# Second layer's expert results added onto x in DRAM by indirect stores, and four small changes where stages meet

## The edit

For the second layer, ScalarE's queue writes x to the first 3125 rows of y2_d and the weights pw to w_d as the expert stage begins. Per 128 rows of a slot GpSimd gathers the 128 weights, VectorE multiplies the result by them, and the indirect store adds onto the rows of x (compute_op add); a slot's store waits for the slot before to have landed. At the end four transfers from DRAM to DRAM, two on each of two queues, copy y2_d to the output. Beside that: four edge columns fewer are sorted by indirect stores and four more by products (SCAT); the one-hot of edge types is made in parts of 64 columns inside the first gather stage, and VectorE's other preparations for that stage come before the end of the sort; the first combine group after the first expert stage has one tile rather than two; the last store of hx_d in the second layer goes in four parts; the destinations of the first two batches are loaded ahead of the second layer's weights; and the first layer's attention steps in the middle of its gather stage are cut in five parts each.

```diff
-SCAT = 154
+SCAT = 150
+TG = 64
...
-        groups = [range(0, 2)] + [range(a, min(a + 3, T)) for a in range(2, T, 3)]
+        groups = [range(0, 1)] + [range(a, min(a + 3, T)) for a in range(1, T, 3)]
...
+                parts = 4 if g == 2 * T - 1 else 1
                 for j in range(4):
                     sp.wait_ge(s_he[j], g + 1)
-                sp.dma_start(hx_v[t], hst[:, g % 2, :, :]).then_inc(s_hst[g % 2], 16)
+                    if (j + 1) * parts % 4 == 0:
+                        rs = slice(2 * (j + 1) - R // parts, 2 * (j + 1))
+                        sp.dma_start(hx_v[t, :, rs, :], hst[:, g % 2, rs, :]).then_inc(s_hst[g % 2], 16)
...
             def scatter(k):
                 pool.wait_ge(s_mo[k % 2], HEAD + n * SR + k // 2 + 1)
                 for a, u in enumerate(rows_of(k)):
-                    g.indirect_dma_start(y2_d, bass.IndirectOffsetOnAxis(desr[:, u:u + 1], axis=0), ysb[k % 2][:, a, :], None)\
+                    g.indirect_dma_start(y2_d, bass.IndirectOffsetOnAxis(desr[:, u:u + 1], axis=0), ysb[k % 2][:, a, :], None,
+                                         **(dict(compute_op=ALU.add) if n else {}))\
                         .then_inc(s_ys[k % 2], 16)
...
+            def weights(k):
+                for a, u in enumerate(rows_of(k)):
+                    c = 2 * (k % 2) + a
+                    g.indirect_dma_start(wrow[:, c:c + 1], None, w_d, bass.IndirectOffsetOnAxis(wdr[:, u:u + 1], axis=0))\
+                        .then_inc(s_wr[k % 2], 16)
...
+            pool.wait_ge(s_wd, 16)
+            for k in range(2):
+                weights(k)
+            pool.wait_ge(s_xin, 32)
             for k in range(SLOTS):
                 if k + 3 < SLOTS:
                     gather(k + 3)
+                if k:
+                    pool.wait_ge(s_ys[(k - 1) % 2], 16 * row_count(1, (k - 1) // 4, (k - 1) // 2 % 2, (k - 1) % 2))
                 scatter(k)
+                if k + 2 < SLOTS:
+                    weights(k + 2)
...
+        def final_rows(eng, half_):
+            rows = NODES // 4
+            for q in range(2 * half_, 2 * half_ + 2):
+                rs = slice(rows * q, NODES if q == 3 else rows * (q + 1))
+                eng.dma_start(out[rs], y2_d[rs]).then_inc(s_out, 16)
...
+            if n:
+                act.dma_start(y2_d[0:(T - 1) * P].rearrange("(t p) d -> p t d", p=P), x[:, 0:T - 1, :]).then_inc(s_xin, 16)
+                act.dma_start(y2_d[(T - 1) * P:NODES], x[0:LAST, T - 1, :]).then_inc(s_xin, 16)
+                act.wait_ge(s_pw, 1)
+                act.dma_start(w_d.rearrange("(m t p) a -> p m (t a)", m=2, p=P), pw[:, :, :],
+                              allow_slow_non_contiguous=True).then_inc(s_wd, 16)
...
+                summed.then_inc(s_yw, 1)
+                dve.wait_ge(s_wr[z], 16 * row_count(0, r, h, z))
+                dve.wait_ge(s_yw, 4 * r + 2 * h + z + 1)
+                for a in range(halves):
+                    last = v.tensor_scalar(ysb[z][:, a], ysb[z][:, a], wrow[:, 2 * z + a:2 * z + a + 1], None, ALU.mult)
+                last.then_inc(s_mo[z], 1)
...
-            for t in range(T):
-                dve.wait_ge(s_ch[t % 8], 16 * (t // 8 + 1 + (TI if t % 8 < U else 0)))
-                combine(dve, 1, t, yg[1][:, t % 8])
-            dve.wait_ge(s_cmbd, HEAD + (n + 1) * T)
...
+            sp.wait_ge(s_dls, 16)
+            for b in range(2):
+                load_destinations(b)
             gnn_weights_sp(sp, 1)
             hx_store(sp, 1)
...
             results_done(sp, 1)
-            for t in range(T):
-                rows = LAST if t == T - 1 else P
-                if t >= 8:
-                    sp.wait_ge(s_cmbd, HEAD + T + t - 8 + 1)
-                sp.dma_start(yg[1][0:rows, t % 8, :, :], y2_v[t, 0:rows]).then_inc(s_ch[t % 8], 16)
-            sp.wait_ge(s_out, 16 * T)
+            final_rows(sp, 0)
+            sp.wait_ge(s_out, 16 * 4)
...
-            for t in range(T):
-                act.wait_ge(s_cmbd, HEAD + T + t + 1)
...
+            results_done(act, 1)
+            final_rows(act, 1)
+            act.wait_ge(s_out, 16 * 4)
...
+            dve.wait_ge(s_par, 16 * 25)
+            dve.wait_ge(s_w0b, 16 * 2 * KC)
+            for k in range(KC):
+                last = v.tensor_scalar(wq0[:, k, :], wq0[:, k, :], gpre[:, k:k + 1], None, ALU.mult)
+                last.then_inc(s_vw, 1)
...
             dve.sem_inc(s_srt, 1)
-            v.tensor_tensor(toh, typ[:, :].unsqueeze(2).to_broadcast([128, COLS, R]),
-                            iota[:, 0:R].unsqueeze(1).to_broadcast([128, COLS, R]), ALU.is_equal).then_inc(s_toh, 1)
...
+            type_columns(0)
             gather_dve(dve, 0, ch)
```

More of the change, by code:

```diff
@@ L103, in gps_block @@
         y2_d = dram("y2_d", [2 * T * P + ROWS, D])
+        w_d = dram("w_d", [2 * T * P, 1])
         rec_d = dram("rec_d", [128 * COLS, 2])
@@ L158, in gps_block @@
         wo1 = wcat[:, :, 1536:2048].rearrange("p k (a d) -> p k a d", d=D)
+        wrow = wcat[:, 0, 0:4]
+        wdr = wcat[:, 0, 64:64 + UNITS].bitcast(I32)
         wc2 = tmpb[:, 2304:6400].rearrange("p (k n) -> p k n", k=KC)
@@ L352, in gps_block @@
         s_pp = sem("s_pp")
+        s_pw = sem("s_pw")
+        s_wd = sem("s_wd")
+        s_xin = sem("s_xin")
+        s_wr = [sem(f"s_wr{j}") for j in range(2)]
+        s_yw = sem("s_yw")
         s_mw1 = [sem(f"s_mw1{j}") for j in range(2)]
@@ L498, in hx_store, with extra_stores @@
                 g = n * T + t
+                parts = 4 if g == 2 * T - 1 else 1
                 for j in range(4):
                     sp.wait_ge(s_he[j], g + 1)
-                sp.dma_start(hx_v[t], hst[:, g % 2, :, :]).then_inc(s_hst[g % 2], 16)
+                    if (j + 1) * parts % 4 == 0:
+                        rs = slice(2 * (j + 1) - R // parts, 2 * (j + 1))
+                        sp.dma_start(hx_v[t, :, rs, :], hst[:, g % 2, rs, :]).then_inc(s_hst[g % 2], 16)
+        def extra_stores(n, z):
+            return (3 if n >= 1 and z == 1 else 0) + (3 if n == 2 and z == 0 else 0)
         def hx_done(eng, n):
             for z in range(2):
-                eng.wait_ge(s_hst[z], 16 * (((n + 1) * T + 1 - z) // 2 + (3 if n == 2 and z == (T - 1) % 2 else 0)))
+                eng.wait_ge(s_hst[z], 16 * (((n + 1) * T + 1 - z) // 2 + extra_stores(n, z)))
         H = [f0_w1.shape[2], f1_w1.shape[2]]
@@ L672, in moe_pool @@
             pool.wait_ge(s_dest, n + 1)
+            def weights(k):
[3 more added lines that the diff above has]
+                        .then_inc(s_wr[k % 2], 16)
+            if n == 0:
+                for k in range(SLOTS):
+                    if k + 3 < SLOTS:
+                        gather(k + 3)
+                    scatter(k)
+                return
+            pool.wait_ge(s_wd, 16)
+            for k in range(2):
+                weights(k)
+            pool.wait_ge(s_xin, 32)
             for k in range(SLOTS):
@@ L851, in done @@
                     ins.then_inc(s_q, 1)
-                if c == 10:
+                if c == 8:
                     pe.wait_ge(s_v2p, 3)
@@ L856, in mixb @@
                     done(nc.tensor.transpose(pb[7][:, P:P + 4], memk[:, :], ident[0:4, 0:4]))
-                if c == 25:
+                if c == 14:
                     pe.wait_ge(s_v2p, 4)
                     done(nc.tensor.matmul(pb[6][:, 0:128], ones[:, :], dg, start=True, stop=True))
-                if 40 <= c < 45:
-                    if c == 40:
+                if 31 <= c < 36:
+                    if c == 31:
                         pe.wait_ge(s_a2v, 2)
-                    for t in range(U * (c - 40), U * (c - 39)):
+                    for t in range(U * (c - 31), U * (c - 30)):
                         nc.tensor.matmul(pb[7][:, 0:129], tmp[:, t, 128:256], vv[:, t, :], start=(t == 0), stop=False)
-                    if c == 44:
+                    if c == 35:
                         done(nc.tensor.matmul(pb[7][:, 0:129], memk[:, :], memv[:, :], start=False, stop=True))
-                if c == 49:
+                if c == 41:
                     pe.wait_ge(s_v2p, 5)
                     done(nc.tensor.transpose(pb[6][:, 0:128], ctxs, ident[:, :]))
-                if c == 52:
+                if c == 45:
                     pe.wait_ge(s_v2p, 6)
@@ L1061, in ivq, with type_columns @@
             return pb[2][:, 0:BT * 3 * R].rearrange("p (c m) -> p c m", m=3 * R)
+        def type_columns(g):
+            cs = slice(TG * g, min(TG * (g + 1), COLS))
+            nc.vector.tensor_tensor(toh[:, cs], typ[:, cs].unsqueeze(2).to_broadcast([128, cs.stop - cs.start, R]),
+                                    iota[:, 0:R].unsqueeze(1).to_broadcast([128, cs.stop - cs.start, R]), ALU.is_equal)\
+                .then_inc(s_toh, 1)
         def gather_dve(dve, n, ch):
@@ L1204, in mixb, with group @@
             def mixb(c):
-                if c == 4:
+                def group(first):
```

(111 more changed lines are left out.)

## The computation

```python
    x = x + _L1_gnn_ref(...) + _L1_mix_ref(xn[None], ...)[0]
    x = x + _L1_ffn_ref(_layernorm(x, axis=-1)[None], L1_ffn_Wr, ..., L1_ffn_b2)[0]

    # _L1_ffn_ref
        top_p, top_idx = jax.lax.top_k(probs, TOP_K)                 # TOP_K = 2
        weights = top_p / top_p.sum(axis=-1, keepdims=True)
        ...
        h = jax.nn.gelu(jnp.einsum('end,edh->enh', xe, W1) + b1[:, None, :], approximate=False)
        y = jnp.einsum('enh,ehd->end', h, W2) + b2[:, None, :]
        ...
        out = (weights[:, :, None] * sel).sum(axis=1)                # sel: the rows of y of the two chosen experts
```

## Where the time went without the edit

| what | value |
|---|---|
| median of 3 runs | 2870.93 us (2868.11 to 2876.27) |
| the profiled execution: its time, its span | 2877.38 us, 2875.6 us |
| TensorE matmul busy | 2439.3 us, 85% |
| VectorE busy | 1603.2 us, 56% |
| GpSimd busy | 1579.5 us, 55% |
| ScalarE busy | 758.4 us, 26% |
| granted TensorE clock, mean | 0.92 |

### Profiler output for the unedited kernel

The page is one execution under the profiler, slowest core; times in us unless marked ns, Lnnn a source line. Parts: engine busy times, 40 slices in busy tenths (PEclk is TensorE's granted clock), DMA queues, the critical chain, the costliest instruction groups (busy, mean ns, idle before and its releaser), DMA issues.

```text
span 2875.6 us, 39538 instructions
## 1 busy us (share of the span) xinstructions
PE 2439.3 (85%) x9522; PEld 1597.5 (56%) x9522; DVE 1603.2 (56%) x4940; ACT 758.4 (26%) x2284; POOL 1579.5 (55%) x1662
## 2 busy tenths in 40 slices
PE   7999688787875998996899889888887884999994
PEld 3344355454534886444565555555555553888883
DVE  7755566767766424645666666577776665111113
ACT  3499422222212222220111111111110112232331
POOL 1377677777772552005777777577777772232220
PEclk9999899788886999998999999999999985999997
DMA  6311233334434776535555555433333443666665
GB/s 199 132 60 60 80 106 105 101 107 118 120 109 131 254 257 205 184 153 188 180 179 184 169 169 193 135 106 105 106 105 112 123 121 98 206 224 214 205 224 183
DMA packets 209828, 432.05 MB, mean 150 GB/s; under 512 B 39312, under 2 KB 128846, under 8 KB 200174
## 3 DMA queue, kind: packets, MB, share of 16 engines
q1 hardware_dynamic: 130696, 233.99, 23.8%
q0 software_dynamic: 75440, 192.81, 22.3%
q10 hardware_dynamic: 3510, 3.20, 0.3%
HBM read 326.09 MB, written 103.77 MB: 149 GB/s over the span
## 4 chain that ended last, share of the span: by engine, by line
PE 41%; DMA 8%; DVE 6%; issue 3%; POOL 2%; DVEq 1%; ACT 1%; SPq 0%; POOLq 0%; ACTq 0%
PE pb L702 9%; PE pb L977 7%; PE pb L990 7%; PE pb L735 6%; DMA Gf<-hx_d,gid 6%; PE pb L424 4%; POOL Gf L636 2%; PE pb L768 2%; PE pb L774 1%; DVE xc L1109 1%; PE pb L819 1%; DVE oh L1079 1%; DMA hst<-y_d 1%; PE pb L756 1%; PE pb L781 1%
## 5 line engine op out<-in xcount | busy, mean ns | idle before, releaser
L636 POOL DMA_INDIRECT Gf<-hx_d,gid x1245 | 1195.7, 960 | 611.6 <-issue 411.3
L702 PE MATMUL pb<-Gf,oh 128*128 128x256 f32 (+1 forms) x2490 | 801.4, 432 | 230.0 <-DMA Gf<-hx_d,gid 149.9
L702 PEld LDWEIGHTS pb<-Gf,oh 128*128 128x128 f32 x2490 | 459.9, 207 | 521.5 <-issue 223.6
L1109 DVE TENSOR_TENSOR xc<-xc,pb 128x264 f32 (+1 forms) x830 | 349.0, 421 | 301.4 <-PE pb L702 272.6
L1079 DVE TENSOR_SCALAR oh<-iota,dstl,inv 128x128 f32<-128x128 f32 x830 | 299.3, 362 | 0.1
L1027 ACT ACTIVATE moe<-pb,parT 128x256 f32<-128x256 f32 (+1 forms) x384 | 169.9, 447 | 403.0 <-PE pb L977 397.6
L1109 DVE TENSOR_TENSOR accb<-accb,pb 128x256 f32 x415 | 172.9, 417 | 145.2 <-PE pb L702 134.8
L664 POOL DMA_INDIRECT y_d<-moe,desr x112 | 111.5, 996 | 253.5 <-DVE moe L1643 230.0
L1873 POOL DMA_INDIRECT rec_d<-accb x154 | 156.4, 1016 | 151.4 <-DVEq L2169 102.0
L658 POOL DMA_INDIRECT moe<-xn_d,tokr x112 | 108.3, 967 | 238.1 <-PE pb L963 138.4
L735 PE MATMUL pb<-tmpb,xT 128*128 128x512 f32 x400 | 203.2, 635 | 0.5 <-ACT xT L1371 0.5
(11 more groups left out here) (376 smaller groups left out, 3217.9 us busy)
## 6 DMA issues: line engine op xcount, KB each, us to landing
hx_d<-hst SPq DMA_DIRECT2D x74, 1024.0 KB, 4.5
tmpb<-in_L_ffn_W_dram SPq DMA_DIRECT2D x32, 1024.0 KB, 5.7
accb<-in_L_ffn_W_dram SPq DMA_DIRECT2D x32, 1024.0 KB, 6.1
Gf<-hx_d,gid POOLq DMA_INDIRECT x1245
tmpb<-in_L_ffn_W_dram SPq DMA_DIRECT2D x32, 512.0 KB, 4.0
accb<-in_L_ffn_W_dram SPq DMA_DIRECT2D x32, 512.0 KB, 4.5
moe<-dl_d SPq DMA_DIRECT2D x52, 256.0 KB, 3.7
b2c<-in_L_ffn_b_dram SPq DMA_DIRECT2D x64, 128.0 KB, 5.6
```

What stands on the lines that cost most here:

```text
L636: nc.gpsimd.indirect_dma_start(G[:, q, 0:D], None, hx2_d if n == 2 else hx_d, bass.IndirectOffsetOnAxis(gid[:, c:c + 1], axis=0)).then_inc ...
L702: nc.tensor.matmul(pb[bank[c % len(bank)]][:, 0:width], oh[:, k % OHN, :], G[:, q, 0:width], start=True, stop=True).then_inc(s_sg, 1)
L1109: v.tensor_tensor(at, at, pb[bank[c % len(bank)]][:, 0:width], ALU.add).then_inc(s_acc, 1)
```

## Expected

TensorE was taken to pace the last expert stage, its products unchanged, with the saving behind them. End -19, joints -7, -6, -2, attention -2, stall +8 made -28 us: 2843 us, range 2826 to 2865.

## On the chip

The kernel now needs 1.1% less time.

The kernel after took 2838.07 us (median of 4, 2836.76 to 2838.72) beside 2869.52 us for the kernel before in the same comparison: ratio 0.9885, 95% interval 0.9871 to 0.9899, or 33 us less (29 to 37).

A forecast was written before the change was run, and what follows sets the result against it.

The forecast's parts named there:

- the end of the kernel: After the last indirect store: the 38.1 us tail, less 17 for a copy and 2 in front, gives 19 us.
- The copy: End of the kernel: one copy of 3.2 MB, a third of the bytes, takes 12 to 20 us with its start, say 17.
- Weighting and adding: End of the kernel: weighting the last result and its adding store put about 2 us in front of the copy.
- The start of the last expert stage: x and 6400 single weights are written there and the first result waits for the weights: 8 us of stall.
- The price of the write of 6400 single weights: Start of the last expert stage: at 0.084 us per packet, 6400 on 16 engines take about 34 us.
- The early load of destinations: TensorE's 13.5 us wait for the destinations' comparison: loads come early, but gathered rows limit the gain, counted at 7 us.
- The first combine group after the first expert stage: TensorE's wait at the first combine group: about 2 of its 10.1 us are gained.
- The start of the first gather: A 20.8 us wait loses most of the type one-hot, VectorE's small preparations and four stores: about 6 us gained.
- The first layer's attention steps cut in parts: First layer's attention steps: cutting them gives perhaps 2 us.
- The prediction's strongest counter-case: Last expert stage: adding stores land so late that each of 32 slots grows 2 us, about 2907 us; slower: chance 0.06.
- The joints' terms: Where stages meet, and the attention steps: gains of 7 (destinations), 6 (first gather), 2 (combine group) and 2 us (attention).

## Review

### Why the prediction came out near, and which of its steps missed

The forecast was 2843 us, in a range of 2826 to 2865; the measured time is 2838.07, by the ratio 33 us less than before. The main cause of the gain is the one it named, the end of the kernel: after the last result has landed, one copy from DRAM to DRAM of 3.2 MB replaces 9.6 MB of loads and stores through SBUF, and 12.2 us replace 38.1. With the adding stores, the weights and the copy alone the kernel took 2853.13 us beside 2869.55, 19 us faster. With the old end and only the joints (the small changes where one stage meets the next, and the first layer's attention steps cut in parts) it took 2862.71, 9 us faster. Most of the terms of the sum were off: three gains were counted too small, one too large, a stall far too large, and one gain was a loss. These partly cancelled, so that the number came out near is in part luck.

In the table, "old joints" are the traces of four kernels: the kernel before, the one with the new end alone, and the kernel before with half of the additions or half of the loads of its end. "New joints" are two: the kernel after, and the one with the joints and the old end. Each number is us from the first instruction.

| place, us | old joints | new joints |
|---|---|---|
| row ids of the first gather are computed | 324.2 to 326.4 | 319.5 to 320.8 |
| first gather of the first expert stage | 897.0 to 899.9 | 882.3, 884.0 |
| last transposes of the second dense stage | 1289.3 to 1292.8 | 1280.9, 1282.8 |
| first row gather of the second gather stage | 1309.7 to 1313.2 | 1299.3, 1301.4 |
| first gather of the last expert stage | 2416.2 to 2425.8 | 2406.7, 2413.6 |

- **The copy, counted at 17 us, took 12.2.** The step "a third of the bytes, 12 to 20 us, say 17" had the right mechanism: from the last bias addition to the end the kernel before took 41.1 us, 40.7 with half of VectorE's additions left out, and 32.8 with one of the two result rows of a node loaded. The size was off. The copy took just under a third of the old 38.1 us, as it moved a third of the bytes, and the 4 us that the prediction had added for its start did not come on top. All of its bytes were moved in 8 us, at 400 GB/s, near the 383 of the old end's full stretches; start and landing took the other 4. Weighting and adding cost 2.0 us in front, as predicted. The end gave 38.1 less 12.2 and 2.0, which is 23.9 us, not 19.
- **The start of the last expert stage, where x and the weights are written to DRAM, counted at 8 us of stall, cost 2 to 3.** From its first gather to the last bias addition it took 411.1 to 412.5 us in the three kernels that have the whole new end, and 408.9 to 409.5 in the four that have the old one. The price of the write of 6400 single weights was about right (34 us estimated, 26 to 28 measured), in part by luck: its 0.084 us per packet came from SyncE's queue q1, whose packets have 1.8 KB on the mean, and the weights went through ScalarE's queue at 4 bytes each. The step that failed was where it would hurt: the first result waited 9.9 us on VectorE for its weights, and in TensorE's list of waits there is none for it. What it did wait for was the first gathered rows, 8.3 us rather than 5.6. Leaving the write of x out made that 17.2 us; the weights then went out among the gathers, which is the likely cause.
- **The early load of destinations, counted at 7 us, gave at most about 2.** TensorE's wait for VectorE's comparison of the destinations, at the start of the second gather stage, fell from 13.5 to 2.9 us, and 8.1 us appeared behind it: only two batches are loaded early, and the third was issued behind the attention's weights at 1300.2 us and landed 7 us later. The comparison itself came 19.6 us earlier on the mean, but the first row gather, which waits for the last store of hx_d, only 10.9, and the last expert stage began 11.9 us earlier. So the rows seem to set the pace there; the two gather stages between these places scatter by more than the 1 us of difference, and no kernel here put this load back alone. The store of hx_d in four parts, which the sum left out, gave about 2 us: last transposes to first row gather fell from 20.4 to 18.5 us.
- **The first combine group after the first expert stage, counted as a gain of 2 us with one tile instead of two, cost 6 in its stage.** TensorE transposes tile 1 before tile 0's products, so with one tile in the first group these products wait for the whole group of three behind it. With two tiles put back into the kernel after, the stage took 173.1 us instead of 179.6. Whether all of the 6 us reaches the end was not resolved: that kernel took 2832.87 us, but its ratio of 0.9883 (0.9864 to 0.9902) does not part from 0.9885.
- **The start of the first gather, counted at 6 us, gave about 10**: the row ids came 5 us earlier, with four columns fewer to sort by indirect stores, and VectorE's first one-hot then followed them by 2.5 us rather than 8.1, as its preparations had moved into its idle time. This split is read from the traces; no kernel here changed one alone. **The first layer's attention steps cut in parts, counted at 2 us, gave about 5**, by the kernel that had them whole again.
- **The adding stores did not slow the slots.** The prediction's strongest counter-case, each of 32 slots 2 us longer, did not come: from 2415 to 2800 us GpSimd waited for the landing of the store before 9 times, 20.4 us in all and 3.3 at most, and TensorE waited for none of it.

The joints' terms as measured by stage are 10 + 5 + 2 + up to 2, less 6, which is 11 to 13 us at the last expert stage; the timed kernel with the joints alone gave 9 (6 to 13). The prediction had 17. So the joints gave less than forecast, the end gave more and cost less at the start of the last expert stage, and the total was 28 forecast, 33 measured.

### What to carry to other kernels

Price an ending by its bytes first and by its arithmetic second, and see from the windows which of the two is full: here a copy of 3.2 MB replaced 9.6 MB through SBUF, and halving the arithmetic alone bought 0.4 us of 41. Before making a first group smaller, look at what the consumer does ahead: a tile that is ready early is worth nothing if the next tile's step comes before its products. And where two transfers stand in one queue, ask what issues earlier when one of them is taken away.

### What the runs showed of the hardware

A DRAM to DRAM copy in four transfers of 800 KB took 12.2 us from issue to the end. The trace counts all of its 3.2 MB between 2824 and 2832 us, so 400 GB/s were read and 400 written; by windows of 1 us the count goes in lumps, as a packet has 25 KB. The windows of the end of the kernel after:

```profile
2822.00:2826.00 4.00, 0.00 (x0) 0.00 (x0) 0.00 (x0) 0.00 (x0) 0.00 (x0) 0.50 0.67 208
2826.00:2830.00 4.00, 0.00 (x0) 0.00 (x0) 0.00 (x0) 0.00 (x0) 0.00 (x0) 0.50 1.09 400
2830.00:2835.00 5.00, 0.00 (x0) 0.00 (x0) 0.00 (x0) 0.00 (x0) 0.00 (x0) 0.50 0.48 160
```

A write of 25.6 KB as 6400 single elements took 26 to 28 us, as long as some 10 MB would at that rate. The packet counts agree with the Trainium skill, DMA: Bandwidth & Descriptors, section "Rules for kernel authors", by which a non-contiguous last dimension becomes one descriptor per element: q10, ScalarE's queue, has 9622 packets, and 3125 rows of x, 6400 weights and 64 packets of the copy are 9589.

TensorE waited 17.2 us for GpSimd's first gathers of 1 KB rows where such a write was issued 1.1 us after the first of them, and 8.3 to 8.4 us in three kernels where it was issued 3.7 to 4.1 us after, behind the 3.2 MB of x. The Trainium skill, DMA: Bandwidth & Descriptors, section "Queues, rings and completion order", says that each DMA engine goes round the queues that have work, packet by packet; the wait of 17.2 us beside 8.3 fits that, though no run here separates it from other causes of contention.

The write of x, 3.2 MB, held ScalarE's queue for 7.3 to 7.8 us before the next transfer was issued; without it the weights' own issue took 0.41 us.

An indirect store that adds occupied GpSimd for 1.6 us where a plain one took 1.0, and its median from issue to landing, 5.6 us from 2750 us on, was the same as that of the plain one.
